# One stage for layer norm, projection and convolution, and the attention's last 512 tokens divided and projected beside the experts

## The diff under test

Four edits at once.

- The last 512 tokens of the attention: the stage now ends with their sums. The gates of the first two pieces are made first (`best_first`) and turned inside the last block of heads. The division (by DVE's reciprocal instead of logarithm and exponential), the output projection, the routing and the choice of two experts for those 512 tokens are done inside the experts stage, at fixed units; the exponential loads an ACT table and loads the old one back. The semaphores of the earlier stages are cleared by POOL inside the experts stage instead of between two barriers.
- `norm_convolution_stage` replaces the layer norm and the convolution stage. PE multiplies by the identity less the mean weights, so that centred values come out of one matmul; the pieces are unrolled, and each is projected and convolved behind its scaling. The copy of the projection out of PSUM is gone: DVE convolves from PSUM.
- In the scan the square `q = z * z` goes from POOL to ACT.
- The placing uses the centring weights made earlier; it no longer ends with a wait for its scatters. The sorted experts wait for them, load 8 tiles at once with addresses read in advance, and project the first tile before the second group of tiles is turned.

```diff
-        if number + 1 == BLOCKS_ALL and u in (4, 6):
-            items.append(("Y Z"[u - 4], None, None))
+        if number + 1 == BLOCKS_ALL and u in (0, 3, 5, 6):
+            items.append(("A  Y GZ"[u], None, None))
...
+                def turn_gates():
+                    pe.wait_ge(pair_taken, PAIRS * BLOCKS_ALL)
+                    pe.wait_ge(gates_done, 1)
+                    for c in range(ROWS_AHEAD):
+                        for t in range(4):
+                            last = nc.tensor.matmul(pairs[0:E, c, 0, t * TILE:(t + 1) * TILE], gate[:, 4 * c + t, :],
+                                                    ident, start=True, stop=True)
+                        last.then_inc(gates_turned, 1)
...
-                pe.wait_ge(gates_done, 1)
-                for c in range(ROWS_AHEAD):
-                    for t in range(4):
-                        last = nc.tensor.matmul(pairs[0:E, c, 0, t * TILE:(t + 1) * TILE], gate[:, 4 * c + t, :], ident,
-                                                start=True, stop=True)
-                    last.then_inc(gates_turned, 1)
-                put_out(BLOCKS_ALL // GROUPS - 1, bank(len(KINDS) - 2))
-                route(BLOCKS_ALL // GROUPS - 1, bank(len(KINDS) - 1))
...
+                def copy_rows():
+                    act.wait_ge(piece_done, PIECES)
+                    for c in range(ROWS_AHEAD):
+                        act.wait_ge(gates_turned, c + 1)
+                        nc.scalar.activation(ahead[:, c * BANK:(c + 1) * BANK], pairs[0:E, c, 0, :],
+                                             ACT.Copy).then_inc(rows_set, 1)
...
-                f, at = BLOCKS_ALL // GROUPS - 1, len(KINDS) - 2
-                take_sums(f)
-                act.wait_ge(piece_done, PIECES)
-                for c in range(ROWS_AHEAD):
-                    act.wait_ge(gates_turned, c + 1)
-                    nc.scalar.activation(ahead[:, c * BANK:(c + 1) * BANK], pairs[0:E, c, 0, :],
-                                         ACT.Copy).then_inc(rows_set, 1)
-                logarithms(f)
-                reciprocals(f)
-                act.wait_ge(ring_full, at + 1)
-                store(f, at % 3)
-                act.wait_ge(ring_full, at + 2)
-                take_logits(f, (at + 1) % 3)
+                act.preload_act_table_set("gelu_and_others")
+                take_sums(BLOCKS_ALL // GROUPS - 1)
...
                 dve.wait_ge(v_staged, GROUPS * B)
-                best.shift(dve, logits[:, 0:EARLY, :], router[:, E:2 * E])
+                best_first.shift(dve, logits[:, 0:FIRST, :], router[:, E:2 * E])
                 dve.sem_inc(to_exp, 1)
                 dve.wait_ge(exped, 1)
+                best_first.normalize()
+                best_first.pick_first(iota[:, E:2 * E])
+                best_first.pick_second(iota[:, E:2 * E])
+                best_first.gates(gate[:, 0:FIRST, :])
+                dve.sem_inc(gates_done, 1)
+                dve.wait_ge(ring_taken, by_scalar(UNIT_AT[BLOCKS_ALL - 1, "R"]))
+                best.shift(dve, logits[:, FIRST:EARLY, :], router[:, E:2 * E])
+                dve.sem_inc(to_exp, 1)
+                dve.wait_ge(exped, 2)
                 best.normalize()
                 best.pick_first(iota[:, E:2 * E])
                 best.pick_second(iota[:, E:2 * E])
-                best.gates(gate[:, 0:EARLY, :])
-                dve.sem_inc(gates_done, 1)
+                best.gates(gate[:, FIRST:EARLY, :])
...
-                bring_divisors(BLOCKS_ALL // GROUPS - 1)
-                normalize(BLOCKS_ALL // GROUPS - 1)
...
+                def put_out():
+                    pe.wait_ge(ao_done, 1)
+                    nc.tensor.matmul(acc[:, 1, :], w_out[:, :], ao[:, :], start=True, stop=True).then_inc(out_made, 1)
+                def route():
+                    pe.wait_ge(stored, 1)
+                    for t in range(4):
+                        at = N - BANK + t * TILE
+                        last = nc.tensor.matmul(acc[:, 1, t * E:(t + 1) * E], x_in[:, at:at + TILE], router[:, 0:E],
+                                                start=True, stop=True)
+                    last.then_inc(routed, 1)
                 for n in range(UNITS + LAG):
                     if n < UNITS:
                         rise(n)
                     if n >= LAG:
                         down(n - LAG)
+                    if n == 13:
+                        put_out()
+                    if n == U + 1:
+                        route()
...
-                nc.scalar.activation(best.p, logits[:, EARLY:, :], ACT.Exp).then_inc(exped, 1)
-                act.preload_act_table_set("gelu_and_others")
+                def exponential():
+                    act.wait_ge(to_exp, 1)
+                    act.preload_act_table_set("natural_log_exp_and_others")
+                    nc.scalar.activation(best.p, logits[:, EARLY:, :], ACT.Exp).then_inc(exped, 1)
+                    act.preload_act_table_set("gelu_and_others")
                 for n in range(UNITS + HI_LATE):
                     if n < UNITS:
                         gelu(n)
+                    if n == U + 5:
+                        exponential()
...
-                best.shift(dve, logits[:, EARLY:, :], router_bias)
-                dve.sem_inc(to_exp, 1)
+                def invert(m):
+                    of = slice(m * BANK // PIECES, (m + 1) * BANK // PIECES)
+                    dve.wait_ge(divisors_in, 16 * PIECES)
+                    nc.vector.reciprocal(inverse[:, of], divisors[:, of]).then_inc(inverse_done, 1)
+                def store():
+                    dve.wait_ge(out_made, 1)
+                    nc.vector.tensor_scalar(x_in[:, LAST], acc[:, 1, :], bias_out, None, ALU.add).then_inc(stored, 1)
+                def shift_logits():
+                    dve.wait_ge(routed, 1)
+                    nc.vector.tensor_copy(logits[:, EARLY:, :].rearrange("p t e -> p (t e)"),
+                                          acc[:, 1, 0:4 * E]).then_inc(logits_done, 1)
+                    dve.wait_ge(logits_done, 1)
+                    best.shift(dve, logits[:, EARLY:, :], router[:, E:2 * E])
+                    dve.sem_inc(to_exp, 1)
                 for n in range(UNITS + U):
                     if n < UNITS:
                         weigh(n)
-                    if n == U:
+                    if 6 <= n < 6 + PIECES:
+                        invert(n - 6)
+                    if n == 10:
+                        dve.wait_ge(inverse_done, PIECES)
+                        nc.vector.tensor_tensor(ao[:, :], sums, inverse[:, :], ALU.mult).then_inc(ao_done, 1)
+                    if n == 14:
+                        store()
+                    if n == U + 2:
+                        shift_logits()
+                    if n == U + 9:
                         dve.wait_ge(exped, 1)
                         best.normalize()
-                    if n == U + 2:
+                    if n == U + 11:
                         best.pick_first(iota[:, E:2 * E])
-                    if n == U + 4:
+                    if n == U + 13:
                         best.pick_second(iota[:, E:2 * E])
-                    if n == U + 6:
+                    if n == 2 * U:
...
+                for j in range(PIECES):
+                    pool.dma_start(divisors[32 * j:32 * j + 16, :], sums[32 * j + 16:32 * j + 32, :]).then_inc(divisors_in, 16)
+                core.retire_sems(retired)
...
-def layer_norm_stage(core, name, src, dst, mean_w, loads=()):
-def convolution_stage(core, x, w, vecs, xa):
...
+def norm_convolution_stage(core, src, y, turn_w, router, mean_w, w, vecs, xa, loads):
     nc = core.nc
+    CH = N // BANK
+    R = 3
+    HALVES = S // BANK
+    WHOLE, FIRST_HALF, LAST_HALF = (0, S), (0, BANK), (BANK, S)
     with ExitStack() as st:
+        centred = core.ps("c_centred", [D, R, BANK], st)
+        var = core.ps("c_var", [D, BANK], st)
+        ps = core.ps("c_ps", [D, 2, S], st)
...
+        def tokens(c):
+            return slice(c * BANK, (c + 1) * BANK)
+        def span(piece):
+            start, stop = piece
+            return max(start - 1, 0), stop - 1 if stop < S else S
         with nc.Block() as block:
+            @block.sync
+            def _(sp):
+                for to, at in loads:
+                    sp.dma_start(to, at).then_inc(loaded, 16)
+                sp.wait_ge(loaded, 16 * len(loads))
             @block.tensor
             def _(pe):
+                def centre(c):
+                    if c >= R:
+                        pe.wait_ge(normed, c - R + 1)
+                    nc.tensor.matmul(centred[:, c % R, :], turn_w[:, 0:D], src[:, tokens(c)], start=True,
+                                     stop=True).then_inc(centred_done, 1)
+                def variance(c):
+                    pe.wait_ge(squared_done, c + 1)
+                    if c:
+                        pe.wait_ge(log_done, c)
```

(167 more changed lines are left out.)

229 lines of the change are left out of this document (66 added, 163 removed).

## The computation

```python
x = _layernorm(x + _L0_attn_ref(x, ...))
# second block: multi-head latent attention, router, 8 experts, top 2
attn = softmax(Q[..., :KPH] @ K.T / sqrt(KPH))
mla_out = (attn @ V, padded) @ o_w + o_b
probs = softmax(mla_out @ router_w + router_b)
topw, topi = top_k(probs, 2); topw = topw / (topw.sum(-1) + 1e-8)
h1 = gelu(mla_out @ w1 + b1)                     # every expert
moe_out = sum_e combine_e * (h1_e @ w2_e + b2_e)
x = _layernorm(x + (x + 0.3 * moe_out))
# third block
x1 = x @ W1.T
xa = silu(conv1d(x1, conv_w, width 3, padding 1) + conv_b)
delta = softplus(xa @ Wdelta.T + bdelta)
A_bar = exp(delta * A); B_bar = delta * (xa @ Wb.T + bb)
h_st = cumsum(B_bar / cumprod(A_bar)) * cumprod(A_bar)
out_ssm = h_st @ Wc.T + bc + (xa @ Wd.T + bd)
z = out_ssm * silu(out_ssm @ W2.T)
x = _layernorm(x + out_ssm + z @ Wlast.T)
# fourth block: each token goes through the experts of its top 2, the higher index wins
h = relu((x * w_i) @ w1_i.T + b1_i); y = h @ w2_i.T + b2_i
x = _layernorm(x + y)
```

## Baseline

| what | before |
|---|---|
| time, median of 3 runs | 1714.78 us (1713.76 to 1716.13) |
| the profiled execution's own time | 1715.0 us |
| span of the profiled execution | 1713.2 us |
| PE busy | 1547.9 us (90%) |
| DVE busy | 1315.8 us (77%) |
| ACT busy | 1287.9 us (75%) |
| POOL busy | 528.2 us (31%) |
| last sums of the attention to the experts' first matmul | 1156.86 to 1171.86 us |
| layer norm and convolution of the third block | 1378.91 to 1424.24 us |
| scan, up to the start of the placing | 1424.24 to about 1545 us |

### Profiler output for the unedited kernel

One profiled execution on the slowest core, in us unless ns is written; L12 is line 12 of the kernel. 1 busy time (PEld: TensorE's weight loads), 2 busy tenths in 40 slices (PEclk: granted clock), 3 DMA queues, 4 the chain that ended last, 5 costly groups with the idle time before them and its releaser, 6 DMA issues. The chain is left out here.

```text
span 1713.2 us, 38762 instructions
## 1 busy us (share of the span) xinstructions
PE 1547.9 (90%) x13974; PEld 838.9 (49%) x13974; DVE 1315.8 (77%) x1885; ACT 1287.9 (75%) x2465; POOL 528.2 (31%) x749
## 2 busy tenths in 40 slices
PE   8999999999978999999999999997899974774397
PEld 5555555555543344343434444345677721234287
DVE  5777777777759999999999999963645537986376
ACT  5777777777754999889989989986678848764287
POOL 1222222222244110101011011205789914523466
PEclk9999999999995999999999999998999987896699
DMA  2121123232204010011001100005142300003221
GB/s 86 23 99 55 52 78 123 89 111 91 68 22 127 12 31 13 5 22 31 6 5 31 33 5 26 17 1 104 50 96 77 76 16 0 1 0 141 59 65 33
DMA packets 49820, 84.83 MB, mean 50 GB/s; under 512 B 19280, under 2 KB 25176, under 8 KB 49312
## 3 DMA queue, kind: packets, MB, share of 16 engines
q1 hardware_dynamic: 44320, 76.25, 16.1%
q0 software_dynamic: 5376, 6.96, 1.5%
HBM read 32.78 MB, written 23.92 MB: 33 GB/s over the span
## 5 line engine op out<-in xcount | busy, mean ns | idle before, releaser
L1063 ACT ACTIVATE m_probs<-m_ring 128x512 f32<-128x512 f32 x1024 | 542.9, 598 | 79.9 <-PE m_ring L979 64.3
L1142 DVE TENSOR_REDUCE m_half_max<-m_pairs 128x2 f32<-128x1024 f32 x512 | 588.2, 1216 | 13.4 <-PE m_pairs L962 13.0
L441 DVE TENSOR_REDUCE a_neg_max<-a_scores 128x1 f32<-128x1024 f32 x257 | 310.4, 1215 | 91.0 <-PE a_scores L355 91.0
L429 ACT ACTIVATE a_probs<-a_scores,a_neg_max 128x1024 f32<-128x1024 f32 x256 | 285.1, 1114 | 122.4 <-DVE a_neg_max L441 122.4
L994 PE MATMUL m_acc<-m_probs,m_v_aug 128*32 128x256 f32 (+1 forms) x4032 | 327.7, 398 | 0.0
L979 PE MATMUL m_ring<-m_q_max,m_k 32*128 32x512 f32 x1024 | 318.9, 500 | 4.0 <-DVE m_q_max L1156 3.0
L962 PE MATMUL m_pairs<-m_k,m_q 32*128 32x512 f32 x1024 | 264.9, 515 | 13.8 <-DVE m_half_max L1142 9.6
L355 PE MATMUL a_scores<-a_q,a_k_own 64*128 64x512 f32 x516 | 258.4, 617 | 6.0 <-ACT a_probs L429 5.6
L355 PE MATMUL a_scores<-a_q,a_k_other 64*128 64x512 f32 x516 | 256.8, 617 | 1.3 <-ACT a_probs L429 0.8
L979 PEld LDWEIGHTS m_ring<-m_q_max,m_k 32*128 32x128 f32 x1024 | 146.6, 184 | 218.3 <-ACT m_probs L1063 113.3
L485 POOL TENSOR_TENSOR a_scaled<-values,a_inv 128x128 f32<-128x128 f32 x256 | 102.1, 399 | 372.6 <-DVE a_inv L466 241.7
(11 more groups left out here) (284 smaller groups left out, 2135.6 us busy)
## 6 DMA issues: line engine op xcount, KB each, us to landing
sorted_tokens<-a_blank SPq DMA_DIRECT2D x8, 2176.0 KB, 7.4
e_gates<-sorted_results SPq DMA_DIRECT2D x64, 256.0 KB, 8.4
a_k_other<-a_k_own SPq DMA_DIRECT2D x66, 128.0 KB, 2.3
m_k<-m_k_init SPq DMA_DIRECT2D x8, 512.0 KB, 3.8
m_q<-xT SPq DMA_DIRECT2D x8, 512.0 KB, 4.2
f_records<-sorted_tokens SPq DMA_DIRECT2D x40, 68.0 KB, 1.8
e_w<-e_w_dram SPq DMA_DIRECT2D x1, 2064.0 KB, 8.8
xT<-x_t_dram SPq DMA_DIRECT2D x4, 512.0 KB
```

The costliest lines, as they stand in the source:

```text
L429: nc.scalar.activation(probs[:, g, :], scores[:, slot(h * G + g), :], ACT.Exp, bias=neg_max[:, g:g + 1], accum_out=total[:, g:g + 1]).then ...
L441: nc.vector.tensor_reduce(neg_max[:, i % G:i % G + 1], scores[:, slot(i), :], AX, ALU.max, negate=True).then_inc(max_done, 1)
L1063: nc.scalar.activation(probs[:, u % SLOTS, head, :], ring[:, bank, :], ACT.Exp, scale=0.5).then_inc(ring_taken, 1)
L1142: nc.vector.tensor_reduce(half_max[:, pair // PAIRS % 2, at:at + 2], pairs[:, pair % 2, :, :], AX, ALU.max).then_inc(pair_taken, 1)
```

## On the chip

Change in run time: -1.6%.

The changed kernel takes 1690.35 us (median of 4 runs, 1684.28 to 1693.24), against 1715.45 us for the kernel before in the same session: a ratio of 0.9843, with a 95% interval of 0.9811 to 0.9876. That is 25.1 us less. The profiled execution took 1693.24 us, its span is 1691.5 us.

The account below looks back on a forecast made before the run. Dependencies, not any engine, were taken to bound the kernel where the change acts. Terms of -8, -10, -2, -3 and -1 us sum to -24 us, giving 1691 us, range 1679 to 1705.

Parts of the forecast that it names:

- five gains: Whole kernel: attention's end -8 us, layer norm and convolution -10, scan -2, hand-off to the last stage -3, placing -1.
- the 3.5 us that the experts were to give back: Experts stage: moved reciprocals, two ACT table loads and a late exponential fall among the expert units, costing 3.5 us.
- Layer norm and convolution: Stretch of 45.33 us where three engines take turns: one unrolled stage takes about 35 us, -10 us.
- the floor of 27 us of PE work: New layer norm and convolution stage: PE keeps 24 full matmuls, so its busy time is a floor near 27 us.
- The attention's end: From the last sums to the experts' first matmul: 11.5 us off the path, 3.5 us given back, net -8 us.
- The scan: Squaring on ACT takes POOL's rival traffic off DVE; ACT gains 11 us and becomes nearly the bound: -2 us.
- The hand-off to the sorted experts and the placing: Last stage's start: earlier loads and a first projection ahead of the second turn, -3 us; placing's ready centring weights, -1 us.
- The way to a slower end: TensorE's low clock in the new stage (+6 us), ACT bounding the scan (+8), experts giving back 6: about 1718 us; slower 0.07.

## Review

### Why the prediction was right

I forecast 1691 us, with a range of 1679 to 1705 us, from five gains that add up to 24 us, and 1690.35 us was measured, 25.1 us less than the kernel before. The main cause is that engines which took turns now work side by side: the stretch of layer norm and convolution went from 45.3 to 32.9 us, and putting those two stages back alone cost 11.7 us (1698.78 against 1687.06 us). The next is the attention's serial end: putting it back alone cost 8.5 us (1695.60 us). Scan, hand-off and placing gave some 7 us together in the traces. That the sum came within 1.1 us is in part luck: single terms were off by 2 to 5 us (the 3.5 us that the experts were to give back did not come), and the low clock of PE took back some of what they gave (below). Step by step:

- Layer norm and convolution, 10 us expected. The argument was that PE, ACT and DVE were each busy for about half of 45.33 us and that nothing but their order made the stage so long. It became 12.4 us shorter (11.0 to 12.5 us over eleven traces of the new stage), with only 3 us less busy time on each engine. The term that was off is the floor of 27 us of PE work at a granted clock of 0.77: PE was granted 0.86 and needed 24.55 us, and the 8.4 us beside it are what I had allowed. But PE's work is not the floor at all: with the attention's old end put back, PE was granted 0.94 and busy 22.83 us in this stage, which took 32.8 us all the same. With no engine busy for more than 25.8 us, waits between the engines must still set its length. The stage's edits (one matmul for centring, unrolling, no copy, no border) were not taken back one by one, so the share of each is open.
- The attention's end, 11.5 us off and 3.5 us given back by the experts, net 8 us. Undone alone it is 8.5 us, but the pieces differ. The stretch from the last sums to the experts' first matmul went from 15.0 to 4.5 us, 10.5 us off. The experts gave nothing back: they take 205.2 to 207.4 us in every trace of the new code but one (210.0 us), and took 207.0 us before. The reciprocals and table loads found room there. What was given back lies elsewhere: turning the gates early made the last block of heads 1.7 us longer (24.4 against 22.7 us), and 3.6 of the 4.5 us that are left are POOL's drain. Every engine ends a stage with an instruction called drain; ACT's and PE's end with their last piece of work here, POOL's takes 6.3 us beyond its last instruction there. In the kernel before, where that last instruction was the division, it ended 1.5 us behind ACT's, at 1170.5 against 1169.0 us, and hardly showed:

```profile
L935 POOLq DRAIN  x1: 7916/7916/7916, 1162.6 to 1162.6; - x1
...
L935 ACTq DRAIN  x1: 226/226/226, 1168.8 to 1168.8; - x1
```

  In the changed kernel the last POOL instruction makes the low part of the experts' first tokens; with that moved to DVE the gap is 0.9 us.
- The scan, 2 us expected with ACT nearly the bound. It became 3.7 us shorter against the kernel before, and 5.0 us longer again (125.0 against 120.0 us) with the square put back on POOL. Both halves of the argument show: DVE's busy time fell by 13.2 us (101.17 to 87.96 us; one step with two SBUF inputs from 1102 to 757 ns), and DVE then waited 18.7 us for ACT. The size was low: I gave no figure for what DVE gets back, and a square took ACT 618 ns, not the 710 ns that I assumed.
- The hand-off to the sorted experts and the placing, 3 and 1 us expected: 1.2 to 2.1 us longer in the trace with the old hand-off put back, and 1.0 us for the ready weights (the placing's first turn starts 0.04 us behind its stage's start, and 1.04 us before).
- The way to a slower end that I gave (a low clock through the new stage, ACT as the scan's bound, the experts stalled) did not come; ACT did become the busiest engine in the scan (99.83 of 120.0 us), and it was still shorter.

The terms measured in traces without the clock's drop in the last block of heads add up to about 30 us (10.5 less 1.7 at the attention's end, 1.8 in the experts, 12.4, 3.7, 1.0 and 2.3 us), more than the 25.1 us of the runs. The profiled run of the changed kernel shows one reason: there the granted clock fell to 0.51 for 10 us in that block, which cost 4.1 us (28.5 against 24.4 us). A second trace of the same kernel has no drop, but its last block began 3.5 us late behind a longer stretch at 0.50, from the entry of the second attention until about 560 us. The drop came in five of twelve traces, once also with the attention's old code, so the change is not needed for it; whether it makes it likelier and why it comes are open, and a few more small matmuls in the block did not settle it (the block became 3.0 us longer by them).

### What to carry to other kernels

Where no engine is busy for most of a stage (here 27.45 us of 45.33 at most), look for engines that wait for one another in turn: merging two such stages, with each piece normalised, projected and convolved behind the other, gave 12.4 us here. Before work is taken off a stage's end, look at what every engine's drain does at the border: a late instruction on POOL held it 3.6 us here, and an idle DVE could take it. Moving an elementwise step from POOL to ACT also sped up the DVE steps beside it that have both inputs in SBUF, and it paid here (5.0 us) even though ACT became the busiest engine.

### What the runs showed of the hardware that I had not expected

- POOL's drain at the end of the second attention takes 6.3 us beyond POOL's last instruction, whether that is long (7596 ns behind 1268 ns) or short (6564 ns behind some 0.23 us). At the end of the scan it was 1381 ns, just its last instruction's time. What makes the difference was not tried. The border ahead of the second attention waits for such a drain as well: POOL's ends at 506.6 us, the next to last engine's (SP) at 504.2 us, so some 2.4 us may lie there too.

```profile
L469 POOLq DRAIN  x1: 5787/5787/5787, 500.8 to 500.8; - x1
...
L469 SPq DRAIN  x1: 464/464/464, 503.7 to 503.7; - x1
```

- The granted clock differs between executions of the same code: in one and the same stretch, which PE's records fill, it was 1.00 in one trace and 0.51 in the next. Times of one kernel differ by up to 18 us between runs (1683.93 us at a mean clock of 0.954 to 1702.34 us at 0.944), more than most edits of one stage are worth here, so single stretches had to be compared and not whole times.
- One DVE multiplication of 128x512 took 4.87 us while POOL worked through its row of 1.3 us instructions (below: ten in 12.61 us, and two more behind them); the weighting ahead of it, of the same size, whose first input lies in PSUM, took 0.63 us:

```profile
1172.19 12.61 POOL L1466 TENSOR_TENSOR e_g_parts<-e_gated,e_g_parts 128x512 fp32r<-128x512 f32 x10 [3.12 <-ACT e_g_parts L1358]
1184.77 1.26 POOL L1461 TENSOR_TENSOR e_x_parts<-y,e_x_parts 128x512 fp32r<-128x512 f32 x1
1186.00 1.25 POOL L1466 TENSOR_TENSOR e_g_parts<-e_gated,e_g_parts 128x512 fp32r<-128x512 f32 x1
...
1182.39 0.63 DVE L1399 TENSOR_TENSOR e_gated<-e_up,e_gates 128x512 f32<-128x512 f32 x1
1182.94 4.87 DVE L1439 TENSOR_TENSOR m_ao<-m_sums,m_inverse 128x512 f32<-128x512 f32 x1
```

PE waited 2.4 us for it, once. It has both inputs in SBUF, as the slow steps of the scan have. The Trainium skill (SBUF — State Buffer, "Who interferes with whom") says that the ports which DVE and GpSimd share are an exclusive lock: whoever issues first holds them for the whole instruction, and the other blocks. One POOL instruction of 1.3 us in the way of a multiplication of about 0.7 us would make an estimated 2 us, so the 4.87 us are longer than one such block explains. The trace shows when it ended: at 1187.81 us, 0.56 us behind the end of POOL's row (1187.25 us), and POOL's next instruction starts at 1189.15 us.
